# Attention in two-head steps: the row maxima turned by VectorE, and another order of the TensorE work in the steps

## The diff under test

Four things are changed. The turn of the maxima moves from TensorE and ScalarE to VectorE: `negmax` has 32 columns for 128, and four transposes of 32x32 blocks on VectorE write `mturned` directly, right after the first reduction of the next pair; no score bank is used for it and no score waits for it. The first step of each pair has its product with V in halves too, the first half after the third score. In the steps without maxima (`late_step`) the scores go in the order 0, 2, 1, 3, so that neighbours belong to different heads; the pieces of the output projection stand in groups of up to two and one, and where no pieces stand the product with V goes in halves. GpSimd's first part of the split is a copy in place of a product with ones.

```diff
 MEAN_BEHIND = 4
+TURN_UNIT = 0
 LEAD = 12
 INVERT_STEP = 20
 O_STEP = 22
 O_PIECES = 3
 T_BEHIND = 30
-T_STEP = 4
 PARTS = 4
...
 PIECE = WCOLS // PAIRS
+SQUARE = 32
+SQUARES = P // SQUARE
 LORA_A_COLS = 2 * D + HT * P
...
+def with_maxima(i, r):
+    return i < TURNS - 1 or r < TURN - LEAD
+def score_order(i, r):
+    return (0, 1, 2, 3) if with_maxima(i, r) else (0, 2, 1, 3)
...
         ZROWS = cursor[0]
-        mturned = at("mturned", [MAXUNITS, P], F32)
-        ones = at("ones", [MAXUNITS, P], F32)
+        mturned = at("mturned", [SQUARE, P], F32)
         mrows = [[at(f"mrows{i}_{part}", [MAXUNITS, P], F32R) for part in range(SPLIT)] for i in range(2)]
...
         cursor[0] = max(cursor[0], RP + 4 * (LORA_A_COLS + LORA_B_COLS))
-        negmax = [at(f"negmax{i}", [P, P], F32) for i in range(2)]
+        negmax = [at(f"negmax{i}", [P, SQUARE], F32) for i in range(2)]
         region(RP)
...
                     pool.wait_ge(s_mrow[par], 16 * 2 * SPLIT * (2 * i + r // 2))
-                pool.wait_ge(s_mrows, n + 1)
-                pool.tensor_tensor(mrows[par][0][:, :], mturned[:, :], ones[:, :], ALU.mult).then_inc(s_mhi, 1)
+                pool.wait_ge(s_mturn, SQUARES * (n + 1))
+                pool.tensor_copy(mrows[par][0][:, :], mturned[0:MAXUNITS, :]).then_inc(s_mhi, 1)
                 pool.wait_ge(s_mhi, n + 1)
-                pool.tensor_tensor(mrows[par][1][:, :], mturned[:, :], mrows[par][0][:, :], ALU.subtract)\
+                pool.tensor_tensor(mrows[par][1][:, :], mturned[0:MAXUNITS, :], mrows[par][0][:, :], ALU.subtract)\
                     .then_inc(s_split, 1)
...
-            def keep_turned(i, r):
-                pair = r // KT + 1
-                if not isinstance(i, int) or 4 * i + pair > 0:
-                    a.wait_ge(s_split, 4 * i + pair)
-                a.wait_ge(s_mturn, 4 * i + pair + 1)
-                a.activation(mturned[:, :], turn_bank(r)[0:MAXUNITS, 0:P], ACT.Copy).then_inc(s_mrows, 1)
...
-            def exp_tile(i, r, s):
+            def exp_tile(i, r, n):
                 t = TURN * i + r
-                a.wait_ge(s_score, 4 * t + s + 1)
-                if s == 0 and r >= 2:
+                s = score_order(i, r)[n]
+                a.wait_ge(s_score, 4 * t + n + 1)
+                if n == 0 and r >= 2:
                     a.wait_ge(s_pv, t - 1)
-                a.activation(probs[(r % 2) * 4 + s][:, :], bank[score_bank(r, s)], ACT.Exp, scale=SCALE)\
+                a.activation(probs[(r % 2) * 4 + s][:, :], bank[score_bank(r, n)], ACT.Exp, scale=SCALE)\
                     .then_inc(s_exp, 1)
...
                     exp_tile(i, r, s)
-                if r % KT == T_STEP and not (isinstance(i, int) and i == TURNS - 1 and r > TURN - KT):
-                    keep_turned(i, r)
...
+            def turn_max(n):
+                v.wait_ge(s_mred, MAXUNITS * (n + 1))
+                if n:
+                    v.wait_ge(s_split, n)
+                for g in range(SQUARES):
+                    square = slice(SQUARE * g, SQUARE * (g + 1))
+                    v.transpose(mturned[:, square], negmax[n % 2][square, :]).then_inc(s_mturn, 1)
             def max_step(i, r, units):
                 for q in units if isinstance(units, range) else range(units):
                     pair, unit = unit_of(r, q) // MAXUNITS, unit_of(r, q) % MAXUNITS
-                    if unit == 0 and (pair >= 2 or not isinstance(i, int) or i > 0):
-                        v.wait_ge(s_mturn, 4 * i + pair - 1)
                     v.wait_ge(s_max, TURN_UNITS * i + unit_of(r, q) + 1)
                     col = column_of(unit)
                     v.tensor_reduce(negmax[pair % 2][:, col:col + 1], maxslot[q], AX_X, ALU.max,
                                     negate=True).then_inc(s_mred, 1)
+                    if unit == TURN_UNIT and 4 * i + pair > 0:
+                        turn_max(4 * i + pair - 1)
...
                 max_step(TURNS - 1, r, units_in(TURNS - 1, r))
+                if r == TURN - LEAD:
+                    turn_max(PAIRS - 1)
                 if r == INVERT_STEP:
...
-            def turn_max(i, r):
-                pair = r // KT + 1
-                pe.wait_ge(s_mred, TURN_UNITS * i + MAXUNITS * (pair + 1))
-                if r >= 0:
-                    pe.wait_ge(s_exp, 4 * (TURN * i + r) + 3)
-                else:
-                    pe.wait_ge(s_res, 5 * CHUNKS)
-                pe.transpose(turn_bank(r)[:, 0:P], negmax[pair % 2][:, :], ident[:, :]).then_inc(s_mturn, 1)
...
             pe.wait_ge(s_ones1, 3)
-            pe.wait_ge(s_mrows, 1)
-            def score(i, r, s):
+            def score(i, r, n):
                 t = TURN * i + r
                 pair, kt = r // KT, r % KT
-                if kt == 0 and s == 0:
+                s = score_order(i, r)[n]
+                if kt == 0 and n == 0:
                     pe.wait_ge(s_mrow[pair % 2], 16 * 2 * SPLIT * (2 * i + pair // 2 + 1))
-                if 4 * r + s >= SBANKS or not isinstance(i, int) or i > 0:
-                    pe.wait_ge(s_exp, 4 * t + s - score_behind(r, s))
-                if s == 1 and kt == (T_STEP + 1) % KT and not (isinstance(i, int) and i == TURNS - 1 and r > TURN - KT):
-                    pe.wait_ge(s_mrows, 4 * i + (r - 1) // KT + 2)
+                if 4 * r + n >= SBANKS or i > 0:
+                    pe.wait_ge(s_exp, 4 * t + n - score_behind(r, n))
                 head, half = s // 2, s % 2
                 rows = slice(HALF * head, HALF * head + KROWS)
-                pe.matmul(bank[score_bank(r, s)], kaug[pair // 2 % 2][rows, kt * P:(kt + 1) * P],
+                pe.matmul(bank[score_bank(r, n)], kaug[pair // 2 % 2][rows, kt * P:(kt + 1) * P],
                           qaug[pair % 4][rows, half * CHUNK:(half + 1) * CHUNK],
                           start=True, stop=True).then_inc(s_score, 1)
-            def pv(i, r):
+            def pv_ready(i, r):
...
+            def pv(i, r):
+                pair, kt = r // KT, r % KT
+                pv_ready(i, r)
                 for s in range(4):
...
                 if part == 0:
-                    pe.wait_ge(s_exp, 4 * (TURN * i + r) + 4)
+                    pv_ready(i, r)
                 cols = slice(PVCOLS * part, PVCOLS * (part + 1))
                 for s in range(4):
                     ins = pe.matmul(bank[PVBANK][32 * s:32 * s + 32, cols], v_cur[pair // 2 % 2][:, kt, :],
-                                    probs[(r % 2) * 4 + s][:, cols], start=False,
+                                    probs[(r % 2) * 4 + s][:, cols], start=kt == 0 and part == 0,
                                     stop=kt == KT - 1 and part == 1, skip_group_check=True)
...
                     pe.wait_ge(s_mred, PAIRS * MAXUNITS)
-                    pe.wait_ge(s_mrows, PAIRS)
                     pe.wait_ge(s_wo, 2)
...
-            def step(i, r, with_pv=True, units=2, turned=True, pieces=()):
-                halves = with_pv and units > 0 and (r - 1) % KT > 0
-                for s in range(4):
-                    score(i, r, s)
-                    if units:
-                        max_unit(i, r, s // 2, s % 2)
-                    if s < len(pieces):
-                        project_first(pieces[s])
-                    if halves and s % 2:
-                        pv_half(i, r - 1, s // 2)
-                if with_pv and not halves:
+            def step(i, r):
+                first_half = 2 if (r - 1) % KT == 0 else 1
+                for n in range(4):
+                    score(i, r, n)
+                    max_unit(i, r, n // 2, n % 2)
+                    if n == first_half and i + r > 0:
+                        pv_half(i, r - 1, 0)
+                if i + r > 0:
+                    pv_half(i, r - 1, 1)
+            def late_step(i, r, pieces):
+                for n in range(2):
+                    score(i, r, n)
+                for k in pieces[:2]:
+                    project_first(k)
+                if not pieces:
+                    pv_half(i, r - 1, 0)
+                for n in range(2, 4):
+                    score(i, r, n)
+                for k in pieces[2:]:
+                    project_first(k)
+                if pieces:
                     pv(i, r - 1)
-                if r % KT == T_STEP and turned:
-                    turn_max(i, r)
+                else:
+                    pv_half(i, r - 1, 1)
             pe.wait_ge(s_lev, LORA_TILES)
             for r in range(TURN + 1):
-                step(0, r, with_pv=r > 0)
+                step(0, r)
             for i in range(1, TURNS - 1):
...
                 first = O_PIECES * (r - O_STEP)
-                step(TURNS - 1, r, units=2 if r < TURN - LEAD else 0, turned=r < TURN - KT,
-                     pieces=range(max(0, first), min(CT * DT, first + O_PIECES)))
+                if with_maxima(TURNS - 1, r):
+                    step(TURNS - 1, r)
+                else:
```

(12 more changed lines are left out.)

## The computation

```python
# x: (2, 1024, 512); 32 heads of 16, 8 key/value heads; hidden size 1376, rank 16
def block(x):
    h = layernorm(x)
    q, k, v = heads(h @ w_q), repeat4(heads(h @ w_k)), repeat4(heads(h @ w_v))
    weights = softmax(q @ k.T / sqrt(16))
    x = x + merge(weights @ v) @ w_o
    h = layernorm(x)
    gate, up = lora(h, gate_w, gate_a, gate_b), lora(h, up_w, up_a, up_b)
    return x + lora(silu(gate) * up, down_w, down_a, down_b)
# lora(h, w, a, b) = h @ w.T + (h @ a.T) @ b.T
```

## Where the time went without the edit

| what | value |
|---|---|
| time, median of three runs | 1217.3 us (1216.39 to 1220.19) |
| profiled execution | 1216.91 us, span 1215.0 us |
| TensorE (PE) busy | 1185.9 us, 98% of the span |
| VectorE (DVE) busy | 791.4 us, 65% |
| ScalarE (ACT) busy | 695.1 us, 57% |
| GpSimd (POOL) busy | 209.2 us, 17% |
| granted TensorE clock, mean | 0.991 of full speed |
| DVE reductions of the maxima | 512, 622.6 us, 1224 ns each |
| ACT exponentials | 1024, 555.3 us |
| PE transposes of `negmax` | 32, 9.7 us, 303 ns each |

### Its profile

One profiled execution on the slowest core, in us unless ns is written; L12 is line 12 of the kernel. 1 busy time (PEld: TensorE's weight loads), 2 busy tenths in 40 slices (PEclk: granted clock), 3 DMA queues, 4 the chain that ended last, 5 costly groups with the idle time before them and its releaser, 6 DMA issues.

```text
span 1215.0 us, 19933 instructions
## 1 busy us (share of the span) xinstructions
PE 1185.9 (98%) x8067; PEld 655.4 (54%) x8067; DVE 791.4 (65%) x822; ACT 695.1 (57%) x1295; POOL 209.2 (17%) x229
## 2 busy tenths in 40 slices
PE   5998999999999999999999999989999999999998
PEld 4775333333333333333333333458878887887886
DVE  6665899999999999999999999231242133123112
ACT  3335888888888888888888888452112112201111
POOL 4250212121212112121212122003002000200000
PEclk9997899999999999999999999999999999999999
DMA  7743112121212112121212122131004004001000
GB/s 235 220 152 106 35 46 76 34 77 45 60 51 65 57 47 64 55 68 38 72 46 75 35 63 77 58 127 58 1 39 170 1 35 154 21 18 57 30 1 35
DMA packets 44635, 82.06 MB, mean 68 GB/s; under 512 B 10624, under 2 KB 12672, under 8 KB 43904
## 3 DMA queue, kind: packets, MB, share of 16 engines
q1 hardware_dynamic: 44544, 80.79, 21.2%
HBM read 52.71 MB, written 27.53 MB: 66 GB/s over the span
## 4 chain that ended last, share of the span: by engine, by line
PE 90%; ACT 5%; DVE 2%; DMA 2%; issue 1%; SPq 0%; DVEq 0%; ACTq 0%
PE psum L1247 26%; PE psum L1272 18%; PE psum L1110 13%; PE psum L1112 13%; PE psum L1111 13%; PE psum L1260 4%; ACT probs L817 3%; ACT o_raw L825 1%; PE psum L1140 1%; PE psum L1177 1%; DMA q_parts<-qp 1%; PE psum L1155 1%; DMA w_raw<-w_q 1%; PE psum L1332 1%; DVE stats L893 0%
## 5 line engine op out<-in xcount | busy, mean ns | idle before, releaser
L929 DVE TENSOR_REDUCE negmax<-psum 128x1 f32<-128x1024 f32 x512 | 622.6, 1224 | 48.3 <-PE psum L1140 42.5
L817 ACT ACTIVATE probs<-psum 128x512 f32<-128x512 f32 x1024 | 555.3, 600 | 102.8 <-PE psum L1247 53.4
L1247 PE MATMUL psum<-qaug,kaug 50*128 50x512 f32 x1024 | 384.6, 450 | 7.4 <-ACT probs L817 1.8
L1140 PE MATMUL psum<-kaug,qaug 48*128 48x512 f32 x1024 | 384.6, 455 | 1.2 <-DVE negmax L929 1.2
L1247 PEld LDWEIGHTS psum<-qaug,kaug 50*128 50x128 f32 x1024 | 157.2, 185 | 241.9 <-ACT probs L817 205.9
L1272 PE MATMUL psum<-probs,v_cur 128*32 128x256 f32 x3392 | 271.2, 391 | 0.0
L863 ACT ACTIVATE act<-psum 128x512 f32<-128x512 f32 (+1 forms) x44 | 26.3, 597 | 285.9 <-PE psum L1112 285.9
L1049 DVE TENSOR_TENSOR act<-psum,act 128x512 f32<-128x512 f32 (+1 forms) x44 | 30.4, 692 | 240.4 <-ACT act L863 240.4
L1140 PEld LDWEIGHTS psum<-kaug,qaug 48*128 48x128 f32 x1024 | 153.8, 186 | 13.4 <-DVE negmax L929 9.7
L1272 PEld LDWEIGHTS psum<-probs,v_cur 128*32 128x32 f32 x3392 | 66.8, 108 | 150.0 <-issue 97.7
L1110 PE MATMUL psum<-z2h,w_hi 128*128 128x512 f32 (+1 forms) x352 | 138.9, 395 | 1.7 <-DVE z2l L1076 1.7
(11 more groups left out here) (97 smaller groups left out, 903.4 us busy)
## 6 DMA issues: line engine op xcount, KB each, us to landing
qaug<-q_parts SPq DMA_DIRECT2D x192, 64.0 KB, 2.2
stage<-w_ffn SPq DMA_DIRECT2D x32, 260.0 KB, 2.8
q_parts<-qp SPq DMA_DIRECT2D x16, 512.0 KB, 3.3
o_sums<-o_raw SPq DMA_DIRECT2D x32, 256.0 KB, 2.0
kaug<-k_parts SPq DMA_DIRECT2D x96, 64.0 KB, 2.2
xin<-x SPq DMA_DIRECT2D x16, 256.0 KB, 3.7
o_in<-o_sums SPq DMA_DIRECT2D x16, 256.0 KB
den<-inverted_sums SPq DMA_DIRECT2D x16, 256.0 KB
```

The costliest lines, as they stand in the source:

```text
L817: a.activation(probs[(r % 2) * 4 + s][:, :], bank[score_bank(r, s)], ACT.Exp, scale=SCALE)\
L929: v.tensor_reduce(negmax[pair % 2][:, col:col + 1], maxslot[q], AX_X, ALU.max, negate=True).then_inc(s_mred, 1)
L1140: ins = pe.matmul(maxslot[q][:, half * 512:(half + 1) * 512], qaug[pair % 4][rows, qt * P:(qt + 1) * P], kaug[pair // 2 % 2][rows, half * ...
L1247: pe.matmul(bank[score_bank(r, s)], kaug[pair // 2 % 2][rows, kt * P:(kt + 1) * P], qaug[pair % 4][rows, half * CHUNK:(half + 1) * CHUNK], ...
```

## Expected

VectorE's reductions were taken to bound the loop with maxima. Its 15 us plus 4 and 2 us in the last steps make 21 us, of which 19 were kept: 1198 us, range 1190 to 1209.

## On the chip

The kernel now needs 0.7% less time.

The changed kernel takes 1210.4 us, median of 14 runs (1207.1 to 1216.8), beside 1216.9 us (1213.8 to 1228.9) of the kernel before in as many runs: a ratio of 0.993 with a 95% interval of 0.9904 to 0.9956, so faster by 0.7%. The profiled execution took 1213.2 us with a span of 1211.4 us and a mean granted clock of 0.983.

A forecast was written before the change was run, and what follows sets the result against it.

The forecast's parts named there:

- the loop with maxima: Steps in which maxima are made: a pair gains 1.02 - 0.5, about 0.5 us, and some 29 pairs gain 15 us.
- the hole of 0.43 us: VectorE's wait in a pair where the product with V stands whole: the halves remove its cause, 0.43 of 1.02 us.
- Four transposes at 0.5 us: Added on VectorE in each pair: 0.63 us at the smallest instruction's 0.158 us, estimated 0.5 us with the wait.
- 0.59 - 0.5: New turn in each pair: removes VectorE's 0.59 us wait behind the old turn, adds four transposes estimated at 0.5 us.
- VectorE sets the pace: While maxima are made: reductions run back to back, sixteen need 19.67 us of a pair's 20.69, the rest two holes.
- the hole of the turn: VectorE's wait of 0.59 us in a pair behind the turn, whose bank the next scores await; the change removes its cause.
- The last steps: Steps without maxima: about 0.8 us in five steps with three pieces, 4 us; 0.3 us in six without, 2 us.

## Review

### Why the prediction was right in direction and wrong in size

The forecast was 1198 us, in the range 1190 to 1209; the kernel takes 1210.4 us. It is faster, by 0.7% (ratio 0.993, 0.9904 to 0.9956), but by a third of what was forecast. The main cause of the gain is the twelve steps without maxima: with their old order put back alone, the stretch from the last reduction to the feed-forward part goes from 42.6 to 50.0 us. The main cause of the shortfall is the loop with maxima, which gained 4.2 us where 15 were forecast: the hole in the first step of each pair, a wait of VectorE that the halves of the product with V were to close, stayed at 0.39 us of 0.43. A smaller part, some 3 us, is TensorE's clock, which the forecast didn't look at: at an equal clock the gain is about 10 us, between the medians 6.6.

- **The halves were to remove the hole of 0.43 us in each pair's first step. This is the step that failed.** The prediction took the whole product with V, 1 us long on TensorE, for the cause. The hole only moved: with the whole product VectorE waits for the maximum tile behind it, with the halves for the tile that the first half product parts. In that step no product stands between the second and the third score, so TensorE comes to the step's second maximum tile early and waits for VectorE to release it (0.23 us), and the third score runs without its partner; the time is lost there. With the product whole again a pair took 20.49 us, with the halves 20.48. With the half product behind the second score, as in all other steps, and ScalarE's copy of the pair's result shortened to half its columns so that the product hardly waits for it, the hole vanished and a pair took 20.20 us. The shorter copy without the new order left the hole at 0.39 us and the pair at 20.47. So the order on TensorE makes the hole, and without it the loop took some 8 us less (7.7 us over 28 pairs). That is with half of the result left out; with the whole copy the half product would wait longer, and that was not run.
- **Four transposes at 0.5 us.** They hold VectorE for 0.83 to 0.84 us, 0.20 us each. The term was undersized by 0.33 us a pair. Of the 0.84 us only about 0.42 reach the pair: a plain pair is eight steps of 2.46 us (19.68), 0.38 us of the first step's hole and 0.42 more, which make its 20.48 us. The old turn, TensorE's transpose of the maxima into rows and ScalarE's copy, cost 0.62 us by the same sum (20.68 with it put back alone), so the new one gains 0.20 us. The forecast had it gain 0.59 - 0.5, or 0.09 us: the transposes took longer than assumed, and an absorption that was not foreseen more than made up for it, which is luck.
- **VectorE sets the pace.** The forecast read this from reductions that run back to back at 1.229 us. But behind the transposes ten of them took 11.86 us, 1.186 each, so at 1.229 VectorE was following TensorE, whose half step takes 1.23 us without a wait. That is why a delay of VectorE is partly absorbed, and why the forecast's sum of VectorE's holes and additions does not give the pair.
- **The reciprocal.** In every fourth pair VectorE has a reciprocal of 0.55 us. Before the change it stood in the hole of the turn, and such a pair took 20.69 us like a plain one; now it follows the transposes, and the pair takes 20.91 us for 20.48. The forecast did not look for work that the hole held. Of the 29 pairs 16 plain ones gained 0.21 us each, seven with a further hole of 0.22 us gained about 0.3, and six with the reciprocal lost 0.22: that makes the 4.2 us.
- **The last steps.** 6 us were forecast and 7.1 came, by the mechanism that was forecast: a step with three pieces went from 5.38 to 4.35 us (0.8 was forecast, 1.03 came in four of five; the first gained 0.03, since its pieces waited for VectorE), one without from 2.60 to 2.24 (0.3 forecast, 0.36 came). Two scores of different heads take 0.50 us together where one took 0.49. The Trainium skill, page "TensorE: Matmul & The Clock Gate", part 3 on packing small matmuls, says that matmuls in different row groups run concurrently; the trace agrees.
- **The clock.** Early in the attention TensorE idles, its clock falls from 2.4 to 1.2 GHz and comes back some 20 to 55 us later, at a moment that varies from run to run. In the kernels with the half product in a pair's first step it came back later more often: a mean clock of 0.988 or more was seen in 7 of 36 runs of the three kernels that have it and were run several times (the changed one, the one with the last steps put back, the one with the old turn), and in 41 of 64 runs of the two that have the whole product (the kernel before, and the changed one with it put back). At an equal clock of about 0.990 the change gains about 10 us, 1207.1 to 1208.6 against a median of 1217.6; the medians show 6.6. Why the order of a few steps would move the moment is not shown.

What stays open: spreading the four transposes over several reductions, or turning all four blocks in one instruction, wasn't tried. GpSimd's copy in place of the product, 0.28 us for 0.46, wasn't tried by itself; GpSimd stands waiting before each of the 32, 370 us in all, so little can hang on it. In the last steps the new score order, the grouping of the pieces and the halves of the product were only put back together.

### What to carry to other kernels

A hole on the engine that looks saturated can come from the order of work on the engine that feeds it, as it did here: look at which buffer's turn-around is broken in that step, and test it by moving one instruction, before booking the hole as a gain. An engine that runs back to back at exactly the period of another may be following it; its own pace shows where it catches up after a delay. And a hole may already hold other work, here a reciprocal, which has to be paid once the hole is filled.

### What the runs showed of the hardware

- A 32x32 float32 transpose on VectorE takes 0.20 us, and four in a row 0.83 to 0.84 us until the next reduction starts, against 0.30 us for one 128x128 transpose on TensorE and 0.27 us for ScalarE's copy. The Trainium skill, page "VectorE: DVE Perf Modes", section "The three transpose paths", says that VectorE transposes in blocks of 32x32 only, which is how the kernel uses it, and gives 311 ns for a 128x128 tile in bf16. No run here shows that tile; four float32 blocks, each an instruction of its own, already took 0.83 us.
- A float32 reduction of 128x1024 from PSUM shows 1.22 us in the profile, but several waiting ones start every 1.13 to 1.19 us: two together take 2.35 us.
- At 1.2 GHz the half step of the attention took 2.16 us for 1.23, so the step costs 1.76 times as much and not twice.
